# Experts of three of four batches on tokens sorted by expert, and an opening in halves

**Profile.** One profiled execution on the slowest core, in us unless ns is written; L12 is line 12 of the kernel. 1 busy time (PEld: TensorE's weight loads), 2 busy tenths in 40 slices (PEclk: granted clock), 3 DMA queues, 4 the chain that ended last, 5 costly groups with the idle time before them and its releaser, 6 DMA issues.

```text
span 1490.0 us, 29187 instructions
## 1 busy us (share of the span) xinstructions
PE 1377.3 (92%) x10419; PEld 508.6 (34%) x10496; DVE 1185.5 (80%) x2857; ACT 1085.7 (73%) x1791; POOL 402.0 (27%) x836
## 2 busy tenths in 40 slices
PE   3799999999999999998999988999999998999996
PEld 2232223323222222322333333333333332244564
DVE  3978888789999999998987767899999998852243
ACT  2156776766678888687799755788998986888754
POOL 5510004302410000240451250143515125112234
PEclk8669999999999999999999988999999998899998
DMA  4420010111020010011011100010010110100000
GB/s 133 124 60 21 20 39 25 43 36 35 17 60 6 16 28 17 22 58 31 15 50 26 33 18 10 17 23 22 16 57 23 29 42 14 32 4 5 18 8 15
DMA packets 50674, 47.18 MB, mean 32 GB/s; under 512 B 19744, under 2 KB 34016, under 8 KB 50528
## 3 DMA queue, kind: packets, MB, share of 16 engines
q1 hardware_dynamic: 47696, 43.91, 11.2%
q10 hardware_dynamic: 2832, 1.40, 0.4%
HBM read 24.96 MB, written 20.19 MB: 30 GB/s over the span
## 4 chain that ended last, share of the span: by engine, by line
PE 72%; DVE 13%; issue 5%; POOL 4%; ACT 3%; DMA 1%; SPq 0%; ACTq 0%; POOLq 0%; DVEq 0%
PE PS L677 22%; PE PS L633 13%; PE PS L777 8%; PE PS L788 8%; DVE mx L852 8%; PE PS L650 7%; PE PS L686 4%; PE PS L659 4%; PE PS L701 2%; PE PS L610 1%; DVE bnst L865 1%; ACT PR L1100 1%; ACT PR L1104 1%; PE PS L708 1%; DVE masked L849 1%
## 5 line engine op out<-in xcount | busy, mean ns | idle before, releaser
L852 DVE TENSOR_REDUCE mx<-PS 128x1 f32<-128x512 f32 x1280 | 804.8, 684 | 89.6 <-PE PS L633 79.1
L1100 ACT ACTIVATE PR<-PS 128x1024 f32<-128x1024 f32 (+3 forms) x541 | 494.4, 919 | 178.3 <-PE PS L659 95.0
L677 PE MATMUL PS<-PR,vsb 128*32 128x512 f32 (+3 forms) x3584 | 446.7, 571 | 0.0
L1104 ACT ACTIVATE PR<-PS 128x512 f32<-128x512 f32 (+3 forms) x710 | 359.8, 570 | 86.7 <-PE PS L650 55.3
L650 PE MATMUL PS<-Q,K 27*128 27x512 f16 (+3 forms) x1792 | 391.5, 369 | 32.0 <-DVE mx L852 14.9
L633 PE MATMUL PS<-K,Q 24*128 24x512 f16 (+3 forms) x1792 | 343.8, 375 | 18.8 <-DMA K<-k_st 11.1
L849 DVE CUSTOM_DVE_ANT_0 masked<-PS,causal 128x384 bf16<-128x384 f32 (+3 forms) x512 | 226.8, 487 | 59.4 <-PE PS L633 57.1
L633 PEld LDWEIGHTS PS<-K,Q 24*128 24x128 f16 x1792 | 87.2, 91 | 518.2 <-issue 164.8
L1295 POOL TENSOR_TENSOR acc<-acc,ys 128x256 f32<-128x256 f32 x128 | 94.2, 741 | 264.8 <-ACT ys L1182 246.5
L650 PEld LDWEIGHTS PS<-Q,K 27*128 27x128 f16 x1792 | 104.0, 91 | 126.0 <-DVE mx L852 49.5
L788 PE MATMUL PS<-w,hT 128*128 128x128 f32 x1024 | 145.4, 286 | 0.8 <-DVE mx L852 0.4
(11 more groups left out here) (136 smaller groups left out, 940.8 us busy)
## 6 DMA issues: line engine op xcount, KB each, us to landing
Q<-q_st SPq DMA_DIRECT2D x144, 48.0 KB
K<-k_st SPq DMA_DIRECT2D x140, 48.0 KB
q_st<-part SPq DMA_DIRECT2D x24, 256.0 KB, 3.0
k_st<-part SPq DMA_DIRECT2D x21, 256.0 KB, 3.5
o_st<-OS SPq DMA_DIRECT2D x256, 18.0 KB
oT<-o_st SPq DMA_DIRECT2D x7, 512.0 KB, 4.4
X<-in_L_attn_x_dram SPq DMA_DIRECT2D x4, 512.0 KB, 8.8
out_dram<-acc SPq DMA_DIRECT2D x8, 256.0 KB, 2.3
```

What stands on the lines that cost most here:

```text
L677: ins = nc.tensor.matmul(PS[32 * h:32 * h + 32, AC, o:CH], vsb[j % VRING][:, kt, 9 * head:9 * head + 32], PR[t % PRING][:, h, o:CH], start ...
L852: V.tensor_reduce(top, bank[:, 0:width], AX.X, ALU.max, negate=True).then_inc(vector_taken, 1)
L1100: A.activation(to[:, 2 * g:2 * g + 2, o:CH], PS[:, lo:hi + 1, o:CH], ACT.Exp).then_inc(scalar_taken, 2)
L1104: A.activation(to[:, 2 * g + hp, o:CH], PS[:, k, o:CH], ACT.Exp).then_inc(scalar_taken, 1)
```

**Old kernel.**

| what | before |
|---|---|
| median of 3 runs (lowest to highest) | 1487.22 us (1475.33 to 1487.38) |
| profiled execution, its span | 1491.78 us, 1490.0 us |
| busy PE, DVE, ACT, POOL | 1377.3, 1185.5, 1085.7, 402.0 us |
| mean granted PE clock | 0.952 |
| chain that ended last | PE 72%, DVE 13%, issue 5%, POOL 4%, ACT 3% |
| products with zeros (L686) | 88.3 us in 265 |
| sums of experts on POOL (L1295) | 94.2 us in 128 |

**Computes.**

```python
x = x + _layernorm(attn(_layernorm(x), causal=True))     # 16 heads of 8, layer norm, Wo
src = _layernorm(x)
y = _ln(src + full_attention(src), ln1_g, ln1_b)          # 16 heads of 8
gates = softmax(y @ gW + gb)                              # 8 experts
top2_scores, top2_idx = top_k(gates, 2)
w = (one_hot(top2_idx, 8) * top2_scores[..., None]).sum(1)
h = relu(einsum('nd,edf->enf', y, W1) + b1[:, None, :])   # 128 -> 256, every expert
o = einsum('enf,efd->end', h, W2) + b2[:, None, :]        # 256 -> 128
ff = einsum('ne,end->nd', w, o)
x = x + _layernorm(_ln(y + ff, ln2_g, ln2_b))
```

**Modification.** For batches 0, 1 and 2 each token goes only to its two experts. A piece "rank" counts, with small products, the place of each token in the order by expert, and DVE turns the counts into row numbers and the expert of each of 24 tiles of 128. POOL scatters the tokens to a buffer in memory with 16 indirect transfers, and for each tile gathers the weights of its expert from a copy in memory with one indirect transfer. Six pieces X (four transposes), twelve G (first layer of two tiles) and twelve Z (second layer) take the place of the 64 H and S; results are stored, and POOL gathers them back in 16 indirect transfers, multiplies each by its gate and adds it to XF, which also takes over from the buffer `acc`. The last batch keeps its H and S, no longer placed behind the experts of batch 2. In the opening the first batch is normalised by DVE, and transposed, projected, stored and loaded in halves; the layer norms of the next two are placed earlier. Some rings are shorter.

```diff
-QRING, VRING, PRING, YRING = 6, 3, 3, 6
+QRING, VRING, PRING, YRING = 5, 3, 3, 3
...
+TILES = (2 * N // P + E - 1 + 1) // 2 * 2
+PAIRS = TILES // 2
+WROW = FF + 2 * D + 2
+WRING = 3
...
-            end = self.experts(b, end)
+            end = self.experts(b, 0) if b == APART_BATCH else self.sorted_experts(b, end)
...
-        self.put(("prep", j, "ln"), t, False)
+        self.put(("prep", j, "ln"), -LEAD - 3 + j if j in (1, 2) else t, False)
...
+    def sorted_experts(self, b, t):
+        at = self.put(("moe", b, "rank"), self.step[("moe", b, "top")] + 3)
+        for k in range(2 * NT):
+            self.put(("moe", b, "scatter", k), at + 3 + k // 4, False)
+        load = at + 3 + NT // 2
+        for c in range(NC):
+            self.put(("moe", b, "b", c), max(self.step[("moe", b, "wt")], load) + 2)
+        pieces = [("X", 0)]
+        for r in range(PAIRS):
+            pieces.append(("G", r))
+            if r % 2 and r // 2 + 1 < PAIRS // 2:
+                pieces.append(("X", r // 2 + 1))
+            pieces.append(("Z", r))
+        t = max(t, load)
+        for piece in pieces:
+            stage, n = piece
+            if stage == "X":
+                begin = load if n == 0 else max(load, self.step[("moe", b, "X", n - 1)] + 1)
+                self.put(("moe", b, "xload", n), begin, False)
+                t = max(t, begin + 3)
+            elif stage == "G":
+                begin = at + 3 if n < WRING else max(at + 3, self.step[("moe", b, "Z", n - WRING)] + 1)
+                if b and n < WRING:
+                    begin = max(begin, self.step[("moe", b - 1, "Z", PAIRS - 1)] + 1)
+                self.put(("moe", b, "wload", n), begin, False)
+                t = max(t, begin + 3, self.step[("moe", b, "X", n // 2)] + 1)
+            else:
+                t = max(t, self.step[("moe", b, "G", n)] + 1)
+            t = self.put(("moe", b, *piece), t)
+            if stage == "Z":
+                self.put(("moe", b, "zstore", n), t + 1, False)
+        begin = t + 4
+        for k in range(2 * NT + 2):
+            self.put(("moe", b, "gather", k), begin + k, False)
+        for c in range(NC):
+            done = max(begin + NT * (c + 1) + 2, self.step[("moe", b, "b", c)] + 2)
+            self.put(("moe", b, "ln5", c), done, False)
+            self.put(("moe", b, "ln6", c), done + 5, False)
+            self.put(("moe", b, "put", c), done + 8, False)
+        if b + 2 < B:
+            assert self.step[("moe", b + 2, "w", 0)] > self.step[("moe", b, "put", 1)] + 3
+        return t
...
+        xs_st, ys_st = ([dram(f"{x}s_st{b}", (TILES * P, D), FP32) for b in range(APART_BATCH)] for x in "xy")
+        w_st = dram("w_st", (E * P, WROW), FP32)
...
+        xg, yc = sb("xg", [P, 4, D]), [sb(f"yc{k}", [P, D]) for k in range(4)]
+        xgT, hg, yg = sb("xgT", [P, CH]), sb("hg", [P, CH]), sb("yg", [P, 2 * D])
+        wg = [sb(f"wg{k}", [P, WROW]) for k in range(2 * WRING)]
...
+                elif stage == "rank":
+                    pe.wait_ge(sel_ready, b + 1)
+                    bank = new_narrow(piece)
+                    chosen = sel[:, :, :].rearrange("p t e -> p (t e)")
+                    n = NT * E
+                    nc.tensor.matmul(bank[:, 0:n], strict[:, :], chosen, start=True, stop=False, skip_group_check=True)
+                    for t in range(1, NT):
+                        nc.tensor.matmul(bank[:, t * E:n], every[:, :], chosen[:, 0:n - t * E], start=False,
+                                         stop=t == NT - 1, skip_group_check=True)
+                    for t in range(NT):
+                        nc.tensor.matmul(bank[:, n:n + E], every[:, :], chosen[:, t * E:(t + 1) * E], start=t == 0,
+                                         stop=t == NT - 1, skip_group_check=True)
+                    nc.tensor.matmul(bank[:, n + E:n + E + 1], strict[:, :], every[:, 0:1], start=True, stop=True,
+                                     skip_group_check=True).then_inc(vector_ready, 1)
+                elif stage == "X":
+                    g = PAIRS // 2 * b + piece[3]
+                    pe.wait_ge(xg_loaded, 16 * (g + 1))
+                    bank = new_narrow(piece)
+                    for i in range(4):
+                        ins = nc.tensor.transpose(bank[:, i * P:(i + 1) * P], xg[:, i, :], ident[:, :])
+                    ins.then_inc(scalar_ready, 1)
+                elif stage == "G":
+                    r = piece[3]
+                    g = PAIRS * b + r
+                    wait(pe, scalar_taken, scalar_no[("moe", b, "X", r // 2)] + 1)
+                    pe.wait_ge(wg_loaded[g % WRING], 32 * (g // WRING + 1))
+                    bank = new_narrow(piece)
+                    x = xgT
+                    for i in range(2):
+                        for f in range(2):
+                            k, n = 2 * i + f, 2 * (r % 2) + i
+                            ins = nc.tensor.matmul(bank[:, k * P:(k + 1) * P],
+                                                   wg[2 * (g % WRING) + i][:, f * P:(f + 1) * P],
+                                                   x[:, n * P:(n + 1) * P], start=True, stop=True)
+                    ins.then_inc(scalar_ready, 1)
+                elif stage == "Z":
+                    r = piece[3]
+                    g = PAIRS * b + r
+                    wait(pe, scalar_taken, scalar_no[("moe", b, "G", r)] + 1)
+                    bank = new_narrow(piece)
+                    for i in range(2):
+                        for f in range(2):
+                            k = 2 * i + f
+                            ins = nc.tensor.matmul(bank[:, i * D:(i + 1) * D], hg[:, k * P:(k + 1) * P],
+                                                   wg[2 * (g % WRING) + i][:, FF + f * D:FF + (f + 1) * D],
+                                                   start=f == 0, stop=f == 1)
+                    ins.then_inc(scalar_ready, 1)
...
+                elif stage == "rank":
+                    n, k = NT * E, b % 2
+                    if b:
+                        wait(dve, scattered, 16 * 2 * NT * b)
+                    if b > 1:
+                        wait(dve, combined, NC * (b - 1))
+                    share, count, before, begin = (tiles_e[:, i, :] for i in range(4))
+                    along = lambda x, m: x.rearrange("p (a e) -> p a e", a=1).to_broadcast([P, m, E])
+                    bank = ready(piece)
+                    V.tensor_copy(lane[:, :], bank[:, n + E:n + E + 1])
+                    ch.link(V.tensor_scalar(share, bank[:, n:n + E], 1.0 / P, 0.0, ALU.mult, ALU.add))
+                    square = compared[:, 0:E, :]
+                    ch.link(V.tensor_tensor(square, share.rearrange("p (e a) -> p e a", a=1).to_broadcast([P, E, E]),
+                                            along(number[:, 0:E], E), ALU.is_gt))
+                    ch.link(V.reduce_sum(count, square, AX.X))
+                    ch.link(V.tensor_tensor(square, before_e[:, :, :], along(count, E), ALU.mult))
+                    ch.link(V.reduce_sum(before, square, AX.X))
+                    ch.link(V.tensor_scalar(begin, before, float(P), 0.0, ALU.mult, ALU.add))
+                    V.tensor_tensor(place.rearrange("p (t e) -> p t e", e=E),
+                                    bank[:, 0:n].rearrange("p (t e) -> p t e", e=E), along(begin, NT), ALU.add
+                                    ).then_inc(vector_taken, 1)
+                    taken(piece)
+                    for of, to in ((place.rearrange("p (t e) -> p t e", e=E), where_f), (ge, gate[k])):
+                        for j in range(2):
+                            ins = V.tensor_tensor(picked[:, j, :, :], first_second[:, j, :, :], of[:, :, :], ALU.mult)
+                        ch.link(ins)
+                        ch.link(V.reduce_sum(to[:, :, :].rearrange("p j t -> p (j t)"),
+                                             picked.rearrange("p j t e -> p (j t) e"), AX.X))
+                    V.tensor_copy(where[k][:, :], where_f[:, :, :].rearrange("p j t -> p (j t)"))
+                    ch.link(V.tensor_tensor(compared[:, :, :], along(before, TILES),
+                                            number[:, :].rearrange("p (i a) -> p i a", a=1).to_broadcast([P, TILES, E]),
+                                            ALU.is_le))
+                    ch.link(V.reduce_sum(tile_e, compared[:, :, :], AX.X))
+                    ch.link(V.tensor_scalar(tile_e, tile_e, float(P), -float(P), ALU.mult, ALU.add))
+                    ch.link(V.tensor_tensor(tile_e, tile_e, lane[:, :].to_broadcast([P, TILES]), ALU.add))
+                    V.tensor_copy(wrow[k][:, :], tile_e).then_inc(places_ready, 1)
...
+            def opening():
                 b2 = lambda x: x[:, :, :].rearrange("p a i -> p (a i)")
+                dve.wait_ge(x_loaded[0], 16)
+                for t in range(NT):
+                    ins = V.bn_stats(late_st[:, t, :], X[:, 0, t * D:(t + 1) * D])
+                ch.link(ins)
```

(160 more changed lines are left out.)

231 lines of the change are left out of this document (154 added, 77 removed).

**Effect.** Change in run time: +5.4%.

The changed kernel takes 1560.64 us in the median of 4 runs (1560.49 to 1565.22), against 1483.54 us of the kernel before in the same series: a ratio of 1.0538, 95% interval 1.0512 to 1.0565. It is slower by 77 us, where the prediction had it faster, and outside the predicted range.

What follows compares the result with a forecast made beforehand. The prediction took DVE as nearly full in the middle, PE as the limit from 1400 us on and latency in the opening; 1487 - 20 - 20 - 10 + 22 gave about 1459 us, range 1412 to 1505.

Steps and rivals of the forecast that it cites:

- waits of PE and DVE for the scattered rows: Cost in the sorted batches: PE and DVE wait for rows POOL scatters, 7 us added.
- The counter-case: POOL's 22 indirect transfers before the first sorted tile, over 1.5 us each: about 1515 us; slower by over 1%, chance 0.19.
- The middle: Steps with experts of batches 0 and 1: about 31 freed each, 33 us at most, counted as 20 us less.
- PE's expert work: Expert products on PE in three batches: 36 us less per batch, 109 us in all, little of it time.
- a freed step: A step without expert products, DVE nearly full: gains at most 0.53 us, its zeros already counted.
- The end: From 1400 us on, PE the limit: about 25 pieces of the last batch move forward, 20 us less.
- The opening: Start of the kernel, bound by latency, PE busy 7.6 of 20 us: halves save 10 us.
- The ranking: Some 25 small, chained DVE instructions per ranking: 5 us each, 15 us added in all.

**Why the prediction was wrong.**

The forecast was 1459 us, 28 less than the 1487 us before; measured were 1560.64, 77 more than the 1483.54 us before in its series.

**The main cause is POOL's time in issuing 168 indirect transfers, in bursts, ahead of work on which PE waits.** Each takes POOL 0.97 to 1.00 us, and in a burst 0.30 us pass before the next: 165 us busy in all, at most some 215 with the pauses. With the scatters and weight gathers as plain transfers of the same bytes from SP, at the same steps, the kernel took 1497.72 us, 63 less; with the gathers of results left out as well 1482.56 us, the time of the kernel before (ratio 0.9984, 0.9959 to 1.0008). Both keep the ranking and the sorted products and leave out the sorting of rows. The whole loss, 78 us, went with the indirect transfers; the gain of 28 us that was forecast did not come even then, for reasons further below. The longest wait shows how: fourteen such transfers stood before 1.5 us of splitting the row maxima on POOL, and PE waited 18.45 us. With 8 of the 514 columns in each weight gather and as many gathers the time did not fall (1566.22 us), so it is the issuing and not the traffic of the weights. With the scatters merely spread over more steps, the stretch of steps 224 to 320 got 44 us back, but later gathers then stood before another splitting (13.5 us), and the kernel took 1543.8 us.

**The step that failed: waits of PE and DVE for the scattered rows, put at 7 us.** Steps 224 to 320 took 370.9 us against 310.2 us before, and 320.8 us once no indirect transfer was left: 50 us there. Some 44 of them are four waits of PE in the changed kernel (18.45, 3.7, 11.3 and 10.7 us). Steps 320 to 447 took 405.2 us, and 385.4 us without these transfers: another 20 us. The counter-case was named, 22 transfers in a row before the first sorted tile, but with a threshold (over 1.5 us each) and for one consumer, the sorted rows. At 1.27 us they already cost this much, because they hold up everything behind them on POOL: the splitting, norms, sums; and on SP the loads behind the one that waits for the scatters. The prediction never went through POOL's order to see what stood behind the burst. Its 1515 us were too low as well.

**The middle, put at 20 us less, gave 3.8 us, and only without indirect transfers.** PE's expert work fell by more than forecast, from 289.7 to 169.6 us (the products of both forms, 12.1 us of transposes, 3.1 us of ranking), 120 us against 109. In steps 320 to 400, where PE's waits are short, its busy time fell from 236.6 to 222.1 us and the time from 240.2 to 237.7 us. With no indirect transfer left these steps took 230.7 us, 9.6 less than before, with DVE busy for 217.5 of them: that a freed step is worth little because DVE is nearly full fits this. Steps 320 to 447 together then gained 14.4 us, but steps 224 to 320 lost 10.6 of it again, which leaves 3.8 us (706.2 against 710.0). The freed steps also fill with products of zeros, 88.3 to 125.8 us, which the forecast had counted.

**The end, put at 20 us less, became 8.8 us longer.** From the last value product it took 92.7 us before and 101.5 us changed; with no indirect transfers 91.8 us. So the gathers of the third batch cost about 8 to 10 us, and moving the last batch's products forward gave only 1 us. That products queue in the end was right for the kernel before: PE was busy 75.4 us there, and its one wait of over 0.3 us before its last product was 3.2 us. With no indirect transfers 54 pieces stood there in place of 74, and PE was busy 62.2 us; but it now waited for DVE, 3.4 us for a norm, 3.9 us for the gates of the last half batch and 5.8 us for their transposed copy. DVE did one norm of the third batch ahead of these gates and one between the gates and the copy. The forecast took 20 us of products off PE and did not ask what PE would wait for then. With the third batch's norms set behind the last gates, and the indirect transfers kept, the copy came 35.4 instead of 53.6 us after the last value product, but the time stayed within noise (1557.67 us): another norm then waited 12.87 us for POOL.

**The opening, put at 10 us less, was right, and lost again.** It gained 11.2 us up to the first value product in the profile of the changed kernel, and 14.5 to 17.0 us in six variants with the same opening. Three clearing stores of 1.5 MB held SP's queue 15.5 us, and PE waited 9.5 us for Q and K. With these stores twelve steps apart behind the loads (and other moves) the kernel kept 18 us up to step 48.

**The ranking, put at 5 us a batch, was about right:** in the first batch DVE's instructions for it ran from 702.4 to 707.1 us, and PE waited 2.65 us.

**The clock fell as well.** Mean granted clock 0.952 before, 0.903 after: after the 18.45 us idle the same eight products took 1.94 instead of 1.07 us, with a granted clock of 0.56 in these 5 us, most of them at the lower of the two levels (1.2 GHz of 2.4), and 1.00 in the 7 us before the wait. The three groups of attention products, the same in number, grew from 1182.0 to 1233.2 us. That is why PE's busy time fell by only 27 us: 120 less for experts, 37 more zeros, 51 more for the same products, and some 4 us more in small groups.

What stays open is why steps 224 to 320 take 10.6 us more than before even without indirect transfers. PE's waits at two rankings there, 2.67 and 3.19 us, make about half. SP's added transfers, the norms, the clock (0.89 there against 0.95) and the shorter rings, which no run put back, were not separated.

**What to carry to other kernels.**

Before work is handed to an engine that looks idle, list what stands behind it in that engine's order and who waits for that: POOL was busy 27% of the time and still held PE for 18 us at a stretch. An indirect transfer is to be priced by its issue (1.27 us here) times their number in a burst, not by its bytes. And a product saved on the busiest engine is worth less than its time where a second engine is nearly as full: in steps 320 to 400, with no indirect transfer left, 17 us less of PE's busy time gave 9.6 us, with DVE busy for 217.5 of 230.7 us.

**What the runs showed of the hardware.**

The issue of an indirect transfer of 128 rows took POOL 965 ns with 32 bytes a row and 966 ns with 2056, while the landing went from 2.3 to 3.7 us after issue. The Trainium skill, page "DMA: Bandwidth & Descriptors", section "Anatomy of one DMA — SWDGE (gpsimd) path", calls descriptor generation a small, variable part and puts most of a fixed 2 us into the write receipt. This trace differs from the first: of the 2.3 us until a gather of 4 KB lands, 0.97 us is time of POOL itself, serial from transfer to transfer. How the rest divides no run shows. The Trainium skill, page "Perfetto Trace Analysis", section "DMA Instruction — SWDGE (GPSIMD)", says that the shown window ends when the descriptors are generated and not when the data has moved; this trace agrees, with 0.97 us shown and a landing after 3.7 us.
